# A vision-tower kernel: new load order, preparation spread into the first groups, unread matmuls at transitions, a 256-word clear, and another order of work in the expert loop

**Trace summary.** How to read it: one execution, slowest core, us unless ns; L and a number is a source line. 1 busy time by engine, 2 the same in 40 slices (tenths; PEclk the granted TensorE clock), 3 DMA queues, 4 the chain that set the end, 5 groups by cost and what they waited for, 6 DMA issues and landing times.

```text
span 1001.3 us, 27981 instructions
## 1 busy us (share of the span) xinstructions
PE 812.7 (81%) x7792; PEld 690.9 (69%) x7793; DVE 755.3 (75%) x3156; ACT 580.3 (58%) x1536; POOL 547.7 (55%) x683
## 2 busy tenths in 40 slices
PE   1569899878999999999999610999999999999700
PEld 1469899865667777677667410899999998999700
DVE  1257887834679999878778730599999999999956
ACT  0154433117789999889878410567777676767500
POOL 3000000000078888888788886387878887778710
PEclk9999999989779999989889555799999999999955
DMA  6454550043011111111111131722222222222179
GB/s 136 69 98 71 79 85 7 1 129 116 16 45 50 57 53 50 56 48 49 54 50 49 55 76 35 269 79 71 82 76 73 81 75 67 77 81 76 53 272 396
DMA packets 69076, 84.11 MB, mean 84 GB/s; under 512 B 12051, under 2 KB 53702, under 8 KB 68858
## 3 DMA queue, kind: packets, MB, share of 16 engines
q1 hardware_dynamic: 54282, 54.93, 22.1%
q0 software_dynamic: 12256, 22.50, 7.3%
q10 hardware_dynamic: 2448, 5.57, 1.4%
HBM read 48.15 MB, written 35.71 MB: 84 GB/s over the span
## 4 chain that ended last, share of the span: by engine, by line
PE 30%; POOL 20%; DVE 20%; issue 12%; DMA 6%; ACT 3%; DVEq 1%; POOLq 0%; SPq 0%; ACTq 0%
POOL x_slots L557 12%; PE ps L656 8%; POOL arena L555 7%; PE ps L891 6%; DMA arena<-y_tokens 4%; DVE arena L1298 3%; DVE arena L990 3%; DVE arena L1319 2%; PE ps L737 2%; PE ps L880 2%; PE ps L712 2%; PE ps L882 2%; PE ps L881 2%; ACT arena L1409 1%; DVE arena L1308 1%
## 5 line engine op out<-in xcount | busy, mean ns | idle before, releaser
L557 POOL DMA_INDIRECT x_slots<-arena x192 | 188.4, 981 | 57.2 <-POOL arena L555 54.2
L584 POOL DMA_INDIRECT y_tokens<-arena x184 | 184.2, 1001 | 46.7 <-issue 46.4
L1551 ACT ACTIVATE arena<-ps,b_t 128x256 f32<-128x256 f32 x368 | 155.7, 473 | 46.8 <-PE ps L882 33.5
L891 PE MATMUL ps<-arena 128*128 x1472 | 181.4, 277 | 0.0
L891 PEld LDWEIGHTS ps<-arena 128*128 128x128 f32 x1472 | 172.4, 193 | 1.7
L656 PE MATMUL ps<-wt,arena 128*128 128x128 f32 x960 | 118.8, 281 | 14.3 <-DVE arena L990 14.3
L555 POOL MEMSET arena<- 1x512 f32 x192 | 98.9, 515 | 57.1 <-ACT arena L1432 53.1
L656 PEld LDWEIGHTS ps<-wt,arena 128*128 128x128 f32 x960 | 113.3, 196 | 16.0 <-DVE arena L990 16.0
L880 PE MATMUL ps<-arena 128*128 128x256 f16 x368 | 101.5, 276 | 5.3 <-DVE arena L1267 4.0
L881 PE MATMUL ps<-arena 128*128 128x256 f16 x368 | 101.5, 276 | 0.0
L882 PE MATMUL ps<-arena 128*128 128x256 f16 x368 | 101.5, 276 | 0.0
(11 more groups left out here) (205 smaller groups left out, 1800.7 us busy)
## 6 DMA issues: line engine op xcount, KB each, us to landing
arena<-x_slots SPq DMA_DIRECT2D x92, 130.0 KB
arena<-y_tokens SPq DMA_DIRECT2D x17, 640.0 KB, 14.4
h<-h_rows SPq DMA_DIRECT2D x1, 5440.0 KB, 17.1
out<-h ACTq DMA_DIRECT2D x17, 320.0 KB, 9.1
arena<-x_in SPq DMA_DIRECT2D x64, 84.5 KB
arena<-x_in SPq DMA_DIRECT2D x64, 78.0 KB
h_rows<-h SPq DMA_DIRECT2D x32, 128.0 KB
x_slots<-arena POOLq DMA_INDIRECT x192
```

The lines of the kernel that those rows point to most:

```text
L557: pool.indirect_dma_start(xs_dram, bass.IndirectOffsetOnAxis(ap=slot_i[n][0:rows, t, k:k + 1], axis=0), row[n][0:rows, k, t, :], None).the ...
L584: pool.indirect_dma_start(y_dram, bass.IndirectOffsetOnAxis(ap=y_id[n % 2][:, k:k + 1], axis=0), y_sl[n % 2][:, k, :], None, bounds_check= ...
L891: ins = pe.matmul(ps[6 + m][:, 128 * k:128 * k + 128], hid[m][:, c, 128 * k:128 * k + 128], w2_sb[:, bass.ds(e, 1), c, :].rearrange("p o n ...
L1551: act.activation(hid[m][:, c, :], ps[2 + 2 * m + c // 2][:, SLOT * (c % 2):SLOT * (c % 2) + SLOT], ACT.Relu, bias=b1_t[:, bass.ds(e * FC + ...
```

**Timings so far.**

| what | value |
|---|---|
| time of three runs | 1003.28 us median (1001.14 to 1015.64) |
| profiled execution | 1003.09 us, span 1001.3 us, mean granted clock 0.90 |
| busy PE / DVE / ACT / POOL | 812.7 / 755.3 / 580.3 / 547.7 us |
| first product with gamma (VectorE, L990) starts | 65.48 us |
| granted clock, 240 to 265 us and 625 to 650 us | 0.85 and 0.77 |
| the 18 last scatters of the attention stage, from the first to the last | 588.67 to 619.60 us and 2.22 us to land |
| first matmul of the experts (L865) | 625.88 us |

**Task.**

```python
# x (64, 2, 104, 104); 169 patches + 1 class token per image, 128 wide
def tok(x, gamma, beta, W, b):
    concat = concatenate((x, *four_half_patch_shifts(x)), axis=1)        # 10 channels
    normed = (concat - mean(concat, (1, 2, 3))) * rsqrt(var(concat, (1, 2, 3)) + 1e-7) * gamma + beta
    return conv(normed, W, stride=8) + b
def attn(x, ...):                       # gated linear attention, 4 heads, 16 keys, 32 values each
    q, k, v = x @ Wq.T, x @ Wk.T, x @ Wv.T
    g = log_sigmoid(x @ Wgk1.T @ Wgk2.T + bgk2) / 16
    S = S * exp(g_t) + k_t v_t;  o_t = (q_t / 4) S                       # over the 170 tokens
    o = o * rsqrt(mean(o * o) + 1e-5) * gnorm_w * silu(x @ Wg.T)
    return o @ Wo.T
def ffn(x, ...):                        # 8 experts, the best 2 of each token, 128 -> 512 -> 128
    gates, idx = softmax of the top 2 of x @ router_w
    y_e = layernorm(x + relu(x @ w1[e] + b1[e]) @ w2[e] + b2[e]) * gamma[e] + beta[e]
    return sum of gate_e * y_e over the two experts
h = concat([cls_tok, tok(x)]);  h = h + attn(layernorm(h));  h = h + ffn(layernorm(h))
```

**Patch.** The constants are split: a first part (identity, statistics, epsilons) is loaded at once, the rest after the weights. The images of group 0 are loaded next, half of them by ScalarE's queue, then gamma (SyncE) and beta (ScalarE), then the weights; the preparation's tiles move out of the memory of the token stage into that of later rows of `h`. Gamma's patches are prepared before group 0; beta's, the attention weights and the beta products are made inside groups 0 and 1. The beta product now holds `wt` as the stationary side, computes one image's 170 columns and is transposed. TensorE gets matmuls whose results nothing reads: 7 ahead of the attention stage, 3 and 6 in its first pairs, 8 ahead of the experts. The pad rows go out on two queues, with two slots to a partition. The spacer has 256 words instead of 512, the slot tiles 8 buffers instead of 6. In the expert loop, the hidden layer runs two tiles behind the transposes and the second layer three, and VectorE's, ScalarE's and GpSimd's steps are reordered.

```diff
@@ -40,8 +40,8 @@
...
-SPACER = 512
-XBUF = 6
+SPACER = 256
+XBUF = 8
...
@@ -59,9 +59,9 @@
...
-        ("ident", 128), ("stat_all", 2 * HROWS), ("stat_edge", 2 * HROWS), ("causal", CHUNK),
+        ("ident", 128), ("stat_all", 2 * HROWS), ("stat_edge", 2 * HROWS), ("eps", 8), ("causal", CHUNK),
...
@@ -220,17 +220,17 @@
...
+        AP_ = Arena(h[:, :, :, :].rearrange("p a c n -> p (a c n)"), GPAIRS * PTILES * E_DIM, h_words)
         wn = AP_.take(NSHIFT, CH * PATCH * PATCH)
         wn2 = AP_.take(6, E_DIM)
         wgk1 = AP_.take(E_DIM)
         wgk2t = AP_.take(E_DIM)
         bc = AP_.take(E_DIM)
...
         gbp = [AP_.take(GRID, CH * PATCH, PATCH) for _ in range(2)]
-        assert AP_.at <= 13600
 
...
@@ -351,7 +353,7 @@
...
-        STEADY_TILES = range(12, 12 + XBUF * ((NTILE - 12) // XBUF))
+        STEADY_TILES = range(2 * XBUF, NTILE // XBUF * XBUF)
...
@@ -390,6 +392,15 @@
...
+        def pad_experts(eng, experts):
+            eng.wait_ge(S["pad_first"], 1)
+            regs = [eng.alloc_register(name=f"pad_first_{e}") for e in experts]
+            eng.load(regs, pad_i[0:1, experts[0]:experts[-1] + 1])
+            for r in regs:
+                first = bass.RuntimeValue.of_register_unchecked(r, min_val=0, max_val=NEXP * REGION - SLOT)
+                eng.dma_start(xs_dram[bass.ds(first, SLOT), :].rearrange("(p s) w -> p (s w)", s=2),
+                              pad_row.rearrange("p s w -> p (s w)")).then_inc(S["pad_gone"], 16)
...
-            sp.wait_ge(S["pad_first"], 1)
...
-            for r in regs:
-                first = bass.RuntimeValue.of_register_unchecked(r, min_val=0, max_val=NEXP * REGION - SLOT)
-                sp.dma_start(xs_dram[bass.ds(first, SLOT), :].rearrange("(s p) w -> p s w", s=2), pad_row)\
-                  .then_inc(S["pad_gone"], 16)
+            pad_experts(sp, range(0, NEXP // 2))
...
@@ -452,58 +457,58 @@
...
+        def half_rows(eng, g, par, b):
+            img = a["x"][bass.ds(g * GROUP + b, 1)]
+            eng.dma_start(xh[par][HGRID * b + 1:HGRID * b + GRID, :].rearrange("m (c r) -> m c r", c=CH),
...
+        def edge_rows(eng, g, par):
...
         @block.sync
...
-            sp.dma_start(cst[:], a["consts"]).then_inc(S["c_loaded"], 16)
...
-            sp.wait_ge(S["z_prep"], 1)
...
+            part = cols["causal"][0]
+            sp.dma_start(cst[:, 0:part], a["consts"][:, 0:part]).then_inc(S["c_loaded"], 16)
...
+            sp.wait_ge(S["cleared"], CLEAR_XH0)
+            for b in range(GROUP):
+                main_rows(0, 0, b)
+            for s in range(NSHIFT):
+                sp.dma_start(gb[0][GRID * s:GRID * s + GRID, :].rearrange("i (c r) -> i c r", c=CH),
+                             a["L0_tok_gamma"][CH * s:CH * s + CH].rearrange("c (i p) w -> i c (p w)", p=PATCH))\
+                  .then_inc(S["gam_loaded"], 16)
+            sp.dma_start(wn[:, :, :], a["L0_tok_W"].rearrange("e (s c) p q -> e s (c p q)", c=CH)).then_inc(S["wn_loaded"], 16)
+            for dst, src in (
+                (bc[0:1, :], a["L0_tok_b"].rearrange("(o n) -> o n", o=1)), (bc[1:2, :], a["cls_tok"][0]),
...
+            ):
                 sp.dma_start(dst, src).then_inc(S["w_loaded"], 16)
...
-            load(wn[:, :, :], a["L0_tok_W"].rearrange("e (s c) p q -> e s (c p q)", c=CH))
-            for k, name in ((0, "L0_tok_gamma"), (1, "L0_tok_beta")):
-                for s in range(NSHIFT):
-                    load(gb[k][GRID * s:GRID * s + GRID, :].rearrange("i (c r) -> i c r", c=CH),
-                         a[name][CH * s:CH * s + CH].rearrange("c (i p) w -> i c (p w)", p=PATCH))
...
-            assert n == N_WLOADS, n
+            sp.dma_start(cst[:, part:], a["consts"][:, part:]).then_inc(S["c_rest"], 16)
 
...
-            load_group(0, 0)
+                    main_rows(g, par, b)
+                    half_rows(sp, g, par, (b + GROUP // 2) % GROUP)
+                edge_rows(sp, g, par)
...
+            sp.wait_ge(S["cleared"], CLEAR_XH1)
             load_group(1, 1)
...
@@ -513,10 +518,8 @@
...
-            for t in (bet_t, xh[0], xh[1]):
-                pool.memset(t, 0.0).then_inc(S["pch"], 1)
-            pool.wait_ge(S["pch"], 3)
-            pool.memset(st[:, :], 0.0).then_inc(S["z_prep"], 1)
+            for t in (st[:, :], xh[0], xe, xh[1], bet_t, bt_t):
+                pool.memset(t, 0.0).then_inc(S["cleared"], 1)
 
...
-            pool.wait_ge(S["prep_done"], 1)
-            for t in (gx[0][:, :, :, 0:1], gx[1][:, :, :, 0:1], gx_all[0][:, :, GTOK:], gx_all[1][:, :, GTOK:], xe):
-                pool.memset(t, 0.0).then_inc(S["pch"], 1)
+            for t in (gx[0][:, :, :, 0:1], gx[1][:, :, :, 0:1], gx_all[0][:, :, GTOK:], gx_all[1][:, :, GTOK:]):
+                pool.memset(t, 0.0).then_inc(S["cleared"], 1)
...
@@ -587,7 +589,7 @@
...
             def tile_iteration(at):
-                at(1, with_bias)
+                at(2, with_bias)
                 at(5, scatter_y)
...
@@ -597,34 +599,49 @@
...
             pe.wait_ge(S["c_loaded"], 16)
-            pe.wait_ge(S["w_loaded"], 16 * N_WLOADS)
-            pe.wait_ge(S["small_loaded"], 16 * N_SMALL)
-            T, D = S["t_prep"], S["d_prep"]
...
+            def patch_transposes(k, flat, done):
+                pe.wait_ge(S[flat], 1)
                 for j in range(GRID):
                     ins = pe.transpose(ps[2 + 2 * k + j // 7][:, 65 * (j % 7):65 * (j % 7) + 65],
                                        gbp[k][0:65, j].rearrange("r a b -> r (a b)"), ident[0:65, 0:65])
-                ins.then_inc(T, 1)
...
+                ins.then_inc(S[done], 1)
+
+            def token_weights():
+                pe.wait_ge(S["wn_loaded"], 16)
                 for s in range(NSHIFT):
-                    pe.matmul(o, bet_t[:, s, 128 * t:128 * t + 128], wt[:, s, :], start=s == 0, stop=False)
+                    ins = pe.transpose(ps[s // 4][:, 128 * (s % 4):128 * (s % 4) + 128], wn[:, s, :], ident)
+                ins.then_inc(S["wn_ps"], 1)
+
+            def weight_transposes():
+                pe.wait_ge(S["w_loaded"], 16 * N_WLOADS)
+                pe.wait_ge(S["small_loaded"], 16 * N_SMALL)
+                pe.transpose(ps[5][:, 454:454 + NEXP * FC], b1_n[0:NEXP * FC, :], ident[0:NEXP * FC, 0:NEXP * FC])
+                pe.transpose(ps[5][0:16, 390:390 + NK], wn2[0:NK, 2, 0:16], ident[0:NK, 0:NK])
+                at = 0
+                for w, rows in ((0, NK), (1, NK), (3, 128), (4, 128), (5, 128)):
+                    ins = pe.transpose(ps[7][:, at:at + rows], wn2[0:rows, w, :], ident[0:rows, 0:rows])
+                    at += rows
+                ins.then_inc(S["w_ps"], 1)
+
+            def decay_weights():
+                pe.wait_ge(S["gk2_ready"], 1)
+                pe.matmul(ps[4][:, 256:256 + NK], wgk1[0:16, :], wgk2t[0:16, 0:NK], start=True, stop=True).then_inc(S["gk_ps"], 1)
+
+            def beta_products():
+                pe.wait_ge(S["c_rest"], 16)
+                pe.wait_ge(S["wt_ready"], 2)
+                pe.wait_ge(S["bet_ready"], 1)
+                o = ps[4][:, 0:TOK]
+                for s in range(NSHIFT):
+                    pe.matmul(o, wt[:, s, :], bet_t[:, s, :], start=s == 0, stop=False)
                 x0, _y = cols["cls_sel"]
-                ins = pe.matmul(o, cst[0:2, x0 + 128 * t:x0 + 128 * t + 128], bc[0:2, :], start=False, stop=True)
-            ins.then_inc(T, 1)
+                pe.matmul(o, bc[0:2, :], cst[0:2, x0:x0 + TOK], start=False, stop=True).then_inc(S["bt_ps"], 1)
+
+            def beta_turn():
+                pe.wait_ge(S["bt_copied"], 2)
+                for t in range(PTILES):
+                    ins = pe.transpose(ps[5][:, 128 * t:128 * t + 128], bt_t[:, 128 * t:128 * t + 128], ident)
+                ins.then_inc(S["bt_turned"], 1)
 
             fills = [[[(xmn[par][0:MROWS, j], MROWS) for j in range(*f)] for f in MAIN_FILLS] +
                      [[(xhn[par][0:HROWS, n], HROWS) for n in range(*f)] for f in HALF_FILLS] for par in range(2)]
@@ -651,6 +668,8 @@
                     q = GPAIRS * g + pair
                     if t == 0:
                         need(pe, S["h_added"], q - len(TOKEN_BANKS) + 1)
+                        if q == 1:
+                            pe.wait_ge(S["bt_ready"], 1)
                     at = PT * pair + 128 * t
                     for s in range(NSHIFT):
                         ins = pe.matmul(ps[TOKEN_BANKS[q % len(TOKEN_BANKS)]][:, 128 * t:128 * t + 128],
@@ -675,14 +694,23 @@
                 for k in range(8):
                     if tr:
                         transpose_fill(g, par, k)
+                    if (g, k) == (1, 0):
+                        beta_turn()
                     if k == 3 and stat:
                         stats(g + 1)
                     if 1 <= k <= GPAIRS * PTILES // 2 and y:
                         y_tiles(g - 1, 1 - par, k - 1)
 
-            pe.wait_ge(S["prep_done"], 1)
+            patch_transposes(0, "gam_flat", "gam_ps")
```

(188 more changed lines are left out.)

55 lines of the change are left out of this document (13 added, 42 removed).

**After the run.** Change in run time: -3.3%.

The kernel after the change takes 970.3 us in the median of ten runs (965.62 to 980.46), beside 1003.45 us for the kernel before on the same chips. The ratio is 0.967, with a 95% interval of 0.964 to 0.971. The change is faster by 3.3%. The profiled execution has a span of 970.4 us and a mean granted clock of 0.93.

A forecast was written before the change was run, and what follows sets the result against it. Three stages were to carry the sum: loads at the start, GpSimd pacing attention, TensorE and VectorE nearly full in the expert loop. Minus 23, 38, 4 and 3 gave 1003 - 68 = 935 us, range 912 to 965.

The forecast's parts named there:

- the start: Kernel start: images loaded first, first gamma product at 36 to 40 us instead of 65.5, about 4 us returning; minus 23.
- the attention stage: Attention: GpSimd paces; shorter clear takes pairs from 10.6 us to about 9.8 (first 27) and 9.1 (last five); minus 38.
- the unread matmuls: Where attention and the experts begin: may lift the granted clock of 0.85 and 0.77; minus 4 us.
- the expert loop: Expert loop: TensorE 99% and VectorE 97% busy; new order gives slack, not less work; minus 3 us, mostly while filling.
- The strongest way to the other side: Expert loop: VectorE waiting for ScalarE's four activations, 1 us on each of 92 tiles, about 1027 us; slower given 0.02.
- 65.5 us: At the start: the time the forecast gave for group 0's first gamma product before the change, to become 36 to 40.
- The pad rows: Pad rows: claimed to hide behind the scatters; no time of their own in the sum.

**Why the prediction was wrong.**

The forecast was 935 us, 68 below the time before; 970 us came, 33 below. The direction was right, and the size half. The forecast rested on a 68 us sum: 23 from the start, 38 from the attention stage, 4 from the unread matmuls and 3 from the expert loop. Of the 37 us that the profiled spans fell short of it, 22 lie in the expert stage, 9 at the start, 4 in the unread matmuls, and 2 in the rest. The main cause of the measured outcome is in two parts. The shorter clear on GpSimd gave 36 us in the attention stage: with 512 words put back, that stage went from 369.3 to 409.0 us and the kernel took 1008.3 us, level with the 1007.7 of the kernel before on that chip. And the new order of the expert loop took 19 us back: with the old order alone put back the kernel took 951.4 us, and the stage fell from 338.8 to 319.0 us.

- **The attention stage, forecast at 38 us less, was right in its cause, and in its size partly by luck.** GpSimd paced it, with 0.96 us of indirect DMA, 0.53 us of clear and 0.27 us between per scatter. The clear of 256 words takes 0.30 us, not the 0.27 estimated, and a scatter 1.54 us. Pairs of images went from 10.6 us, six scatters, to 9.4, where TensorE paces. The forecast had 9.8 for 27 pairs and 9.1 for five, which makes 29 us (27 x 0.8 + 5 x 1.5) and not the 38 that it wrote: the sum was too high, and the faster pairs made good for it. The last scatter started 51.1 us earlier in all (620.4 to 569.3 us; 619.60 in the table of the kernel before is the clear ahead of it), of which the start had brought 14.3. From the first attention transpose to the first expert transpose the saving is 36.4 us.
- **The expert loop, forecast at 3 us less, was the step that failed.** The argument was that the new order gives more slack and no more work. It counted each VectorE operation as if its time belonged to it. VectorE had 97% busy time in the loop, so any longer operation lengthens the tile. GpSimd's add of the bias, 0.73 us on two SBUF operands, holds those VectorE operations that the time lines showed longer beside it: the normalisation, the multiply-adds and the product of two elements. Before, it was one tile behind the transposes; in 33 of 58 tiles it waited until VectorE had read the previous sum, and it fell on the normalisation, whose pair took about 0.97 us instead of 0.59: 0.4 us lost. The change put the add two tiles behind, where it starts straight after a scatter and waits for nothing (0.0 us idle before 55 adds). In 18 of 55 tiles it then held both of the last multiply-adds (1.47 us instead of 0.63 for the pair), in 22 a product of two elements per partition (0.90 instead of 0.15): 0.84 and 0.75 us lost. Summed by the mean times over 200 us, the two normalisations, the two multiply-adds and the two-element product of a tile took 1.91 us before (2 x 525 + 2 x 355 + 150 ns) and 2.10 after (2 x 349 + 2 x 496 + 405 ns): 0.19 us more, an estimate of 17 us over 92 tiles, beside the 14.5 that the loop lost. Put back to one tile behind, with all the rest of the new order kept, the kernel took 954.9 us. With the add cut to one column of 128 it took 941.3 us, and TensorE was 99.6% busy in the loop; so the add costs time in the old order too, where the kernel took 951.4.
- **The deeper pipeline also drains longer.** From the last slot transpose to the last second-layer matmul went 6.7 us before and 11.4 after; with the old order 6.7 again. The forecast had no term for the end of the loop. VectorE's waits for ScalarE where one round of eight tiles ends and the next begins are in the traces (1.5 us, seven times in 200 us). With the add one tile behind they were as long (11.8 us in seven), and the loop took 311.9 us, no more than the 312.9 before; no run took them away alone.
- **The strongest way to the other side was named on the wrong wait.** It had VectorE wait in every tile for ScalarE's four activations, 1 us each. VectorE waited for them only at loop borders. The right engine was suspected, for the wrong partner.
- **The start, forecast at 23 us less, gave 14.3 in this profile.** One term was misread: 65.5 us was where the chain of waits entered VectorE's products with gamma, not the first of them. The first starts at 52.7 us in the kernel before, and at 31.0 in the one after, so 21.7 us came in there. By the first accumulating matmul, 66.9 and 50.7 us, 16.2 are left, and 14.3 by the end of the token stage. VectorE then copies beta and the attention weights out inside groups 0 and 1 (some 4 us of copies), as forecast. Across the profiled executions that have the new start and the unread matmuls, it ended between 198.4 and 205.9 us, so this term has a spread of some 7 us. No run put the old start back alone; that these 14.3 us are the new load order's is read from the traces.
- **The unread matmuls, forecast at 4 us less, gave nothing that can be measured.** Without them the kernel took 967.5 us (961.7 to 974.5) beside 970.3. The clock of 1.00 in the attention stage, 0.93 before, came with the shorter clear: with 512 words it was 0.91, although the unread matmuls were there, and without the unread matmuls it was 1.00. Where the experts begin, the clock over the first 25 us was 0.79 before, 0.89 after, and 0.90 without the unread matmuls.
- **The pad rows do hide behind the scatters, as forecast.** They were issued from 553 to 555 us, and the last scatter starts at 569.3.

The terms together: 14.3 + 36.4 - 19.2 - 0.6 at the end of the kernel are 30.9 us, the difference of the two spans.

**What to carry to other kernels.**

When GpSimd works on SBUF operands beside a VectorE that is nearly full, as here at 97%, the moment at which its operation starts is part of the schedule (moving one add by one tile was worth 15 us of 970): compare the duration of the same VectorE operation from line to line and tile to tile before any reordering is called free. An instruction that only spaces others out is a cost of its engine; see whether that engine is the chain before anything else is tuned. And when the lag of a pipeline is deepened, count the buffers that it holds and the tiles that it drains: here the new order with six buffers instead of eight took 1067.8 us.

**What the runs showed of the hardware.**

A VectorE operation on two elements per partition, 0.15 us alone, took 0.90 us beside GpSimd's 0.73 us add and ended 0.04 us after it; two multiply-adds on 128 elements each, 0.63 us alone, took 1.47. A tiny operation lost nearly as much (0.75 us) as two large ones (0.84). Operations that read PSUM and one SBUF tile were not held: VectorE's lower half took 0.41 us in the 20 tiles between 650 and 850 us in which it ran beside the add, as in the other 35. GpSimd's clear of one partition took 515 ns for 512 words and 302 ns for 256, so about 90 ns of it do not scale. From 350 to 550 us of the kernel before the granted clock was 0.93, with TensorE busy in 193 of 200 us and GpSimd pacing the pairs; in the kernel after it was 1.00 from 350 to 500 us, with TensorE pacing them.
